# Mixture-of-experts layer: shared-expert blocks of 4, 4, 4, 2 tiles ahead and 4, 4, 4, 4, 2 behind, and expert rows combined on two engines

**Profiler page.** How to read it: one execution, slowest core, us unless ns; L and a number is a source line. 1 busy time by engine, 2 the same in 40 slices (tenths; PEclk the granted TensorE clock), 3 DMA queues, 4 the chain that set the end, 5 groups by cost and what they waited for, 6 DMA issues and landing times. The chain is left out here.

```text
span 933.0 us, 19337 instructions
## 1 busy us (share of the span) xinstructions
PE 800.8 (86%) x7159; PEld 692.2 (74%) x7159; DVE 643.4 (69%) x1335; ACT 449.5 (48%) x934; POOL 467.6 (50%) x650
## 2 busy tenths in 40 slices
PE   3255458999999999999895896999999999999985
PEld 3255446677777777776565686999999999998864
DVE  6999456788889888978636773646556456463895
ACT  4212021676776666666552332556556565554320
POOL 1999132335544556655576906266566565623000
PEclk9566677799999999999987897999999999999998
DMA  9432379757676556666110202434434445311672
GB/s 320 194 70 47 70 148 178 97 83 99 103 103 91 82 82 83 95 88 91 30 60 23 94 1 84 123 126 128 165 128 151 140 131 169 126 35 51 205 254 90
DMA packets 98900, 103.53 MB, mean 111 GB/s; under 512 B 26264, under 2 KB 89336, under 8 KB 98808
## 3 DMA queue, kind: packets, MB, share of 16 engines
q1 hardware_dynamic: 90696, 80.92, 40.2%
q0 software_dynamic: 7680, 20.98, 6.8%
q10 hardware_dynamic: 432, 0.39, 0.2%
HBM read 45.02 MB, written 31.46 MB: 82 GB/s over the span
## 5 line engine op out<-in xcount | busy, mean ns | idle before, releaser
L1661 PE MATMUL bank<-xt,split 128*128 128x320 f32 (+3 forms) x1440 | 250.2, 331 | 9.6 <-DVE hf L1873 4.9
L1661 PEld LDWEIGHTS bank<-xt,split 128*128 128x128 f32 (+1 forms) x1440 | 223.3, 182 | 26.0 <-DVE hf L1873 6.9
L916 DVE TENSOR_REDUCE mx<-bank 128x2 f32<-128x512 f32 x256 | 164.7, 686 | 41.7 <-PE bank L1078 41.2
L1873 DVE TENSOR_TENSOR hf<-bank,sg 128x320 f32<-128x320 f32 (+3 forms) x120 | 63.1, 526 | 141.7 <-ACT sg L1767 139.6
L849 ACT ACTIVATE pr<-bank 128x512 f32<-128x512 f32 x256 | 139.6, 598 | 39.0 <-PE bank L1082 37.9
L1690 PE MATMUL bank<-split,hid 128*128 128x256 f32 (+1 forms) x1008 | 127.2, 286 | 6.8 <-DVE h_tok L1906 6.8
L1690 PEld LDWEIGHTS bank<-split,hid 128*128 128x128 f32 (+1 forms) x1008 | 123.9, 192 | 7.7 <-issue 7.0
L1922 POOL DMA_INDIRECT pair_rows_scratch<-yb,pair_of x80 | 78.2, 978 | 101.4 <-ACT yb L1787 81.9
L1767 ACT ACTIVATE sg<-bank 128x320 f32<-128x320 f32 (+3 forms) x120 | 56.1, 468 | 129.7 <-PE bank L1661 126.7
L1915 POOL DMA_INDIRECT xg<-y_scratch,row_of x80 | 91.3, 1141 | 53.9 <-issue 23.8
L1078 PE MATMUL bank<-split 48*128 48x256 f32 x512 | 103.1, 316 | 15.8 <-DVE mx L916 9.6
(11 more groups left out here) (210 smaller groups left out, 1308.4 us busy)
## 6 DMA issues: line engine op xcount, KB each, us to landing
split<-raw SPq DMA_DIRECT2D x189, 128.0 KB, 4.9
pair_rows_scratch<-zero SPq DMA_DIRECT2D x4, 2048.0 KB, 15.5
raw<-pair_rows_scratch SPq DMA_DIRECT2D x32, 256.0 KB, 3.6
raw<-in_L_ffn_w_gate_dram SPq DMA_DIRECT2D x16, 352.0 KB, 3.5
raw<-in_L_ffn_w_up_dram SPq DMA_DIRECT2D x16, 352.0 KB, 4.3
h_scratch<-h_out SPq DMA_DIRECT2D x32, 128.0 KB, 2.8
y_scratch<-y SPq DMA_DIRECT2D x16, 256.0 KB, 2.9
raw<-in_L_ffn_w_down_dram SPq DMA_DIRECT2D x16, 256.0 KB, 4.4
```

What stands on the lines that cost most here:

```text
L916: nc.vector.tensor_reduce(mx[:, :, 2 * j + k], psum[S1B + k].rearrange("p (t s) -> p t s", t=QT), AX.X, ALU.max).then_inc(s1_max, 1)
L1661: last = mm(psum[bank + q % 2][0:FW[f], 0:cw], gu[:, l, dt, g, f * P:f * P + FW[f]], x_view(i, r)[:, dt, c0:c0 + cw], start=(m == 0), stop ...
L1873: TT(hf[0:FW[f], q % 2, 0:cw], psum[UB + q % 2][0:FW[f], 0:cw], sg[0:FW[f], q % 2, 0:cw], ALU.mult).then_inc(hf_ready, 1)
```

**Starting point.**

| what | us |
|---|---|
| median of 3 runs | 937.6 |
| profiled execution, its own time | 934.8 |
| its span | 933.0 |
| PE busy (share of the span) | 800.8 (86%) |
| DVE busy | 643.4 (69%) |
| POOL busy | 467.6 (50%) |
| gate and up of a shared block: 36 matmuls of 128x512 (at 845.80) | 8.54 |
| down of a shared block: 36 matmuls of 128x256 (at 868 to 872.4) | 4.45 |
| down of an expert: 45 matmuls of 128x256 (at 854.18) | 5.53 |
| one combine operation of VectorE, 128x256, x64 | 0.483 |
| TensorE's waits for VectorE's product (L1873), 863 to 933 us: 3 waits | 4.5 |
| reads of result rows: 32 of 256 KB, issue to landing | 3.6 |
| stores of the output: 8 of 512 KB, issue to landing | 4.4 |

**Reference program.**

```python
# N = 4096 tokens, E = 16 experts, K = 2 per token, C = 640 slots per expert, F = 352
vals, idx = jax.lax.top_k(softmax(x_tokens @ router_w + router_b), K)
vals = vals / (jnp.sum(vals, axis=-1, keepdims=True) + 1e-09)
expert_inputs = jnp.zeros((E, C, d)).at[idx_flat, pos_c].add(x_pair)
expert_outputs = jax.vmap(_mlp)(expert_inputs, w_gate, w_up, w_down)   # silu(h@wg) * (h@wu) @ wd
gathered = expert_outputs[idx_flat, pos_c] * (vals_flat * within)[:, None]
output_tokens = gathered.reshape(N, K, d).sum(axis=1)
return x + _mlp(x, sw_gate, sw_up, sw_down) + output_tokens
```

**Modification.** The same 32 tiles of the shared expert go in blocks of 4, 4, 4 and 2 ahead of the experts and 4, 4, 4, 4 and 2 behind. The row list is still made in the third block. The last expert's down product is placed after the first third of the next block's gate-and-up product instead of after all of it, and so is the copy of its rows by ScalarE. The two rows of a token are neighbours in the table (pair number 2 x token + choice, before: choice x 4096 + token), so that a read takes 2 KB in a piece instead of 1 KB. Tiles 0 to 15 are combined by GpSimd (one product of 128x512 and two sums of 128x256 a tile), tiles 16 to 31 by VectorE as before; the reads alternate between the two halves, in the same 8 buffers, and the last four tiles are stored as two pieces of two tiles.

```diff
 
         def done(ins):
             ins.then_inc(self.const, 1)
@@ -1337,12 +1338,14 @@
...
         base = self.SHIFT + self.E * self.CAP
         link(V.tensor_tensor(v, bank, v, ALU.add))
         link(TS(a, v, 0.0, None, ALU.is_equal))
-        link(STT(out=b, in0=self.iota_s, scalar=self.ids[:, 0, 0:1], in1=a, op0=ALU.add, op1=ALU.mult))
+        link(STT(out=b, in0=self.iota_s, scalar=self.first[:], in1=a, op0=ALU.add, op1=ALU.mult))
         link(STT(out=a, in0=a, scalar=base + self.PAIRS, in1=v, op0=ALU.mult, op1=ALU.add))
         link(V.tensor_tensor(a, a, b, ALU.add))
         link(TS(pair_of, a, -1.0, None, ALU.add))
-        TS(row_of, pair_of, self.PAIRS // 2 - 1, None, ALU.bitwise_and).then_inc(done, 1)
...
-    FIRST = 3
+    BLOCKS = (4, 4, 4, 2), (4, 4, 4, 4, 2)
+    FIRST = len(BLOCKS[0])
...
-
-    UNITS = ([("s", n) for n in range(FIRST)] + [("e", n) for n in range(E)]
-             + [("s", n) for n in range(FIRST, T // 4)])
+    POOLED = T // 2
+    STORE_AFTER = {16: 0, 24: 1}
+    STORE_LAST = (2, 4, 3, 5, 6)
+
+    sizes = BLOCKS[0] + BLOCKS[1]
+    shared = [("s", sum(sizes[:k])) for k in range(len(sizes))]
+    UNITS = shared[:FIRST] + [("e", n) for n in range(E)] + shared[FIRST:]
     NU = len(UNITS)
...
-    NT = [NS if is_expert(i) else 4 for i in range(NU)]
-    COLS = [[(0, CAP // 2), (CAP // 2, CAP // 2)] if is_expert(i) else [(0, 4 * P)] for i in range(NU)]
+    NT = list(BLOCKS[0]) + [NS] * E + list(BLOCKS[1])
+    COLS = [[(0, CAP // 2), (CAP // 2, CAP // 2)] if is_expert(i) else [(0, NT[i] * P)] for i in range(NU)]
...
@@ -1665,6 +1674,8 @@
                     if is_expert(i) and is_expert(i + 1):
                         for k in TURN.get(j, ()):
                             turn(i + 1, k)
+                    if i == LAST + 1 and j == 0:
+                        down(LAST)
...
-                if i:
+                if i and i - 1 != LAST:
                     down(i - 1)
...
-                    t0 = 4 * P * UNITS[i][1]
-                    A_(x_view(i, 0), y_t[:, :, t0:t0 + 4 * P], ACT.Copy).then_inc(x_hi, 1)
+                    t0 = P * UNITS[i][1]
+                    A_(x_view(i, 0), y_t[:, :, t0:t0 + NT[i] * P], ACT.Copy).then_inc(x_hi, 1)
...
+            def rows_out(i):
+                n = UNITS[i][1]
+                for j in range(R[i]):
+                    q = DN[i] + j
+                    act.wait_ge(d_ps, q + 1)
+                    if j == 0 and n:
+                        act.wait_ge(sent[(n - 1) % 2], 16 * NS * ((n - 1) // 2 + 1))
+                    w = min(2, NS - 2 * j)
+                    A_(yb[:, 2 * j:2 * j + w].rearrange("p s d -> p (s d)"), psum[DB + q % 2][:, 0:w * D],
+                       ACT.Copy).then_inc(yb_ready, 1)
...
+                        if i == LAST + 1 and j == 0:
+                            rows_out(LAST)
...
+                if i and is_expert(i - 1) and i - 1 != LAST:
+                    rows_out(i - 1)
...
             def combine(t):
-                k = t % YG
-                dve.wait_ge(yg_in[k], 16 * (t // YG + 1))
+                n = 2 * (t - POOLED) + 1
+                k = n % YG
+                dve.wait_ge(yg_in[k], 16 * (n // YG + 1))
                 ht = h_tok[:, t]
                 for m in range(2):
                     STT(out=ht, in0=yg[:, k, m], scalar=gate[:, m, t:t + 1], in1=ht, op0=ALU.mult,
                         op1=ALU.add).then_inc(comb, 1)
-                    dve.wait_ge(comb, 2 * t + m + 1)
+                    dve.wait_ge(comb, 2 * (t - POOLED) + m + 1)
...
-                        if (i, j) == (FIRST - 1, 2):
+                        if (i, j) == (FIRST - 2, 2):
                             dve.wait_ge(router.list_ps, T // router.QT)
                             router.indices(link, list_bank, pair_of[:], row_of[:], rows_ready)
...
                         if i > LAST + 1:
-                            upto = T * max(FT * (i - LAST - 2) + j - 1, 0) // (FT * (NU - LAST - 2) - 2)
+                            upto = min((T - POOLED) * (FT * (i - LAST - 2) + j) // (FT * (NU - LAST - 2) - 2),
+                                       T - POOLED)
                             if upto > done:
                                 dve.wait_ge(h_done, added)
-                            for t in range(done, upto):
+                            for t in range(POOLED + done, POOLED + upto):
                                 combine(t)
                             done = upto
...
-                        t0 = 4 * UNITS[m][1] + 2 * j
+                        t0 = UNITS[m][1] + 2 * j
...
+            link = Chain(pool, pool_chain).link
+            for t in range(POOLED):
+                k = 2 * t % YG
+                pool.wait_ge(yg_in[k], 16 * (2 * t // YG + 1))
+                ht, rows = h_tok[:, t], yg[:, k]
+                link(G.tensor_tensor(rows, rows, gate[:, :, t:t + 1].to_broadcast([P, 2, D]), ALU.mult))
+                if t % 2 == 0:
+                    pool.wait_ge(h_done, t // 2 + 1)
+                link(G.tensor_tensor(ht, ht, rows[:, 0], ALU.add))
+                G.tensor_tensor(ht, ht, rows[:, 1], ALU.add).then_inc(comb_pool, 1)
...
-            y2_v = y2_dram[0:2 * NTOK].rearrange("(m t p) d -> t p m d", m=2, p=P)
+            y2_v = y2_dram[0:2 * NTOK].rearrange("(t p m) d -> t p m d", m=2, p=P)
...
-            def store(g):
-                sp.wait_ge(comb, 8 * g + 8)
-                sp.wait_ge(h_done, 2 * g + 2)
-                sp.dma_start(o_v[:, 4 * g:4 * g + 4], h_tok[:, 4 * g:4 * g + 4]).then_inc(out_st, 16)
-
-            for t in range(T):
-                if t >= YG:
-                    sp.wait_ge(comb, 2 * (t - YG) + 2)
-                sp.dma_start(yg[:, t % YG], y2_v[t]).then_inc(yg_in[t % YG], 16)
-                if t % 4 == 3 and t >= YG + 3:
-                    store(t // 4 - 2)
-            for g in range(T // 4 - 2, T // 4):
-                store(g)
-            sp.wait_ge(out_st, 16 * (T // 4))
+            def store(t0, t1):
+                if t0 < POOLED:
+                    sp.wait_ge(comb_pool, t1)
+                else:
+                    sp.wait_ge(comb, 2 * (t1 - POOLED))
+                    sp.wait_ge(h_done, t1 // 2)
+                sp.dma_start(o_v[:, t0:t1], h_tok[:, t0:t1]).then_inc(out_st, 16)
+
+            for n in range(T):
+                if n >= YG:
+                    if n % 2:
+                        sp.wait_ge(comb, n - YG + 1)
+                    else:
+                        sp.wait_ge(comb_pool, (n - YG) // 2 + 1)
+                sp.dma_start(yg[:, n % YG], y2_v[POOLED + n // 2 if n % 2 else n // 2]).then_inc(yg_in[n % YG], 16)
+                if n in STORE_AFTER:
+                    g = STORE_AFTER[n]
+                    store(4 * g, 4 * g + 4)
+            for g in STORE_LAST:
+                store(4 * g, 4 * g + 4)
+            for t in range(T - 4, T, 2):
+                store(t, t + 2)
+            sp.wait_ge(out_st, 16 * (T // 4 + 1))
```

More of the change, by code:

```diff
@@ L1304, in __init__ @@
         self.rw, self.rb = right("rw", [P, self.DT, E]), right("rb", [P, E])
-        self.ids = right("ids", [P, 2, T])
+        self.ids, self.first = right("ids", [P, 2, T]), right("first", [P, 1])
         self.pmod, self.column = right("pmod", [P, 2, T]), right("column", [P, 2, T])
@@ L1317, in __init__ @@
                       "sums_ps", "pos_ready", "slot_ready", "rows_hot", "rows_hot_2", "list_ps", "y_stored"))
-    CONST = 11
+    CONST = 13
     def row_pair(self, a, b):
@@ L1332, in constants @@
         isl, ids = whole[:, 2 * P:2 * P + self.NSLOT], whole[:, 3 * P:3 * P + 2 * self.T]
+        first = whole[:, E:E + 1]
         def done(ins):
@@ L1339, in constants @@
         done(G.iota(isl, pattern=[[P, self.NSLOT]], base=-(1 << 17) - E * self.CAP, channel_multiplier=0))
-        done(G.iota(ids.rearrange("p (m t) -> p m t", m=2), pattern=[[self.PAIRS // 2, 2], [P, self.T]], base=1,
-                    channel_multiplier=1))
+        done(G.iota(ids.rearrange("p (m t) -> p m t", m=2), pattern=[[1, 2], [2 * P, self.T]], base=1,
+                    channel_multiplier=2))
+        done(G.iota(first, pattern=[[1, 1]], base=1, channel_multiplier=1))
         done(G.memset(self.ones, 1.0))
         done(G.memset(self.run[:, 0], 0.0))
-        pool.wait_ge(self.const, 6)
+        pool.wait_ge(self.const, 7)
         done(G.tensor_copy(self.em, em))
+        done(G.tensor_copy(self.first[:], first))
         done(G.tensor_copy(self.iota_p, ip))
@@ L1485, in indices @@
         link(TS(pair_of, a, -1.0, None, ALU.add))
-        TS(row_of, pair_of, self.PAIRS // 2 - 1, None, ALU.bitwise_and).then_inc(done, 1)
+        TS(row_of, pair_of, 1, self.PAIRS // 2 - 1, ALU.logical_shift_right, ALU.bitwise_and).then_inc(done, 1)
 class ExpertWeights:
@@ L1611, in experts @@
         yg_in, comb, out_st = [sem(f"yg_in{k}") for k in range(YG)], sem("comb"), sem("out_st")
+        comb_pool, pool_chain = sem("comb_pool"), sem("pool_chain3")
         def need(eng, done, n):
```

(4 more changed lines are left out.)

**Estimate beforehand.** TensorE was taken to bound both stretches; 8 us ahead of the experts and 13 us behind sum to 21 us, TensorE ending near 907, and GpSimd's last stores may add 2 or 3 us. Predicted 917 us, range 911 to 926.

**Effect.** New time over old: 0.9899, so faster.

The changed kernel takes 929.76 us, the median of 20 runs (921.15 to 935.74), against 937.39 us, the median of 20 runs of the kernel before (931.67 to 942.59, and one of 2,496.94). The ratio is 0.9899 with a 95% interval of 0.9873 to 0.9925: faster by about 1%, where 2% was forecast. The ratio leaves out the runs of a slower state of the chip, three of them of the changed kernel.

What follows compares the result with a forecast made beforehand.

Steps and rivals of the forecast that it cites:

- the price of VectorE's part: Behind the experts: VectorE keeps 32 combines, about 16.5 us in four blocks, near 11 us a block against TensorE's 13.
- The step ahead of the experts: Block of two tiles, about 6.7 us, covers the row wait; experts end about 2 us sooner, 6.3 us leaves behind: 8 us.
- One part of the sum: Ahead of the experts: first 48 matmuls of expert 0 take 10.05 us where the same take 7.20 us later.
- 6.3 us of moved work: Shared work gone from behind the experts, 6.3 us of the 8 us gain forecast from the block ahead.
- 13 us of waits and clock for the split: Behind the experts: TensorE's waits of 11.3 us and most of the 2.2 us of low clock go.
- GpSimd's own time: Combining behind the experts: near 2.9 us a tile, 16 tiles 46 us, ending near 907, level with TensorE.
- The prediction's own way to the other side: GpSimd and VectorE hold each other up: 4.8 us a GpSimd tile, about 942 us; slower by over 0.5%: 0.03.

**Why the prediction missed: the front held, the relief of VectorE did not.**

**Main cause.** The change was forecast to save 21 us (937.6 to 917) and saved about 1% (929.76 against 937.39 us, the medians of 20 runs each). The missing part is that VectorE did not get relief from having half of its combine operations taken away: each that stayed took 831 ns instead of 483, because GpSimd was at the same time running sums and products that read SBUF, and the two engines held each other up. With GpSimd's arithmetic left out, and nothing else changed, VectorE's operation was back at 483 ns and the kernel took 918.78 us; with GpSimd kept busy by memsets, which write SBUF and read nothing, 917.31 us. The stretch behind the experts (from the start of the down product of expert 14, the last but one, to the end of TensorE's last matmul) is 88.5 us before, 80.5 us with the change and 69.2 us in both of these kernels: 11.3 us are lost to the two engines holding each other up.

**The step that failed** is the price of VectorE's part: that it "keeps 32 combines, about 16.5 us", which with its other work is near 11 us a block against TensorE's 13, so that TensorE's waits go. It took the duration of an operation from a stretch in which GpSimd did nothing. The runs showed 26.6 us of combines, and about 4 us more on the low halves (816 instead of 680 ns for one of 128x512, 1,079 instead of 689 for 96x512, 1,870 instead of 1,220 for 128x1024). VectorE was busy 58.3 us of the stretch, against 43.2 with GpSimd's arithmetic left out: 15 us more. From 865 to 922 us it was busy 52.0 of 57 us. TensorE waited 7.4 us for its products, and nothing for them with GpSimd's arithmetic left out. The rest of the 11.3 us is lower clock: the last down product of four tiles took 5.63 us at a granted clock of 0.76, against 4.43 us, and the whole stretch was at 0.96 of the full 2.4 GHz against 1.00.

**The step ahead of the experts held.** It said that a block of two tiles fills the wait for the fetched rows, that the experts end about 2 us sooner, and that 6.3 us of work is gone from behind them. The wait of 5.89 us went. From the down product that follows the third block's gate-and-up product to that of expert 14 the kernel took 280.8 us instead of 282.4, with two more tiles finished: 1.6 us sooner. Over all profiles it was 279.2 to 280.8 us in the four with the new blocks and 281.9 and 282.4 us in the two with the old ones. The stretch with the new blocks and all combining on VectorE was 83.2 us, against 88.5 before: 5.3 us. One part of the sum was too large: the first 48 matmuls of expert 0 were to come down from 10.05 to 7.20 us and took 8.81 (granted clocks 0.69, 1.00 and 0.81), after TensorE had again stood 2.2 us around the transposes.

**Without that, the tail would have come out as forecast, by two errors that cancel.** Forecast was 6.3 us of moved work and 13 us of waits and clock for the split, 19.3 us; with GpSimd's arithmetic left out the stretch shrank by 88.5 - 69.2 = 19.3 us. The parts are 5.3 us (88.5 to 83.2, with the new blocks, the earlier down product and the new row layout) and 14.0 us (83.2 to 69.2, combining taken from VectorE at no cost to it). Each is off by 1 us, so the exact agreement of the sum is luck. The earlier reads came too: the first was issued 19.3 us after the start of the down product of expert 14, before it was 24.6 us.

**GpSimd's own time was about right.** Forecast was 2.9 us a tile; its three groups add up to (20.3 + 14.9 + 14.1) / 16 = 3.1 us. It too was held up (its sums took 880 to 929 ns, 740 when VectorE was quiet), but it was through at 916.7 us, ahead of TensorE at 924.2.

**The prediction's own way to the other side** named the two engines holding each other up, but priced it on GpSimd alone (4.8 us a tile, and VectorE waiting for reads), as the strongest case of a slower kernel, for which it gave 3 in 100. The holding up happened; it was VectorE's operations that grew, GpSimd's chain did not become the limit, and more than half of the gain went, not all.

**The trace of before showed it.** In the attention stage a VectorE operation with both inputs in SBUF ran at times beside GpSimd's work, and its eight instances spread fourfold (duration ns, min/median/max). Three of them, and what GpSimd ran beside them (nothing at 309.55):
```profile
L1388 DVE TENSOR_TENSOR xg<-xg x8: 281/314/1114, 302.7 to 524.4; 128x128 f32<-128x128 f32 x8
```
```profile
302.62 1.04 POOL L701 TENSOR_TENSOR xn<-h_tok,mv 128x512 f32<-128x512 f32 x1 [1.20 <-PE bank L1050]
302.69 1.11 DVE L1388 TENSOR_TENSOR xg<-xg 128x128 f32<-128x128 f32 x1
...
309.55 0.28 DVE L1388 TENSOR_TENSOR xg<-xg 128x128 f32<-128x128 f32 x1
...
469.93 0.78 POOL L1452 TENSOR_SCALAR xg<-xg,column,ids 128x80 f32<-128x80 f32 x1
470.00 0.28 DVE L1388 TENSOR_TENSOR xg<-xg 128x128 f32<-128x128 f32 x1
```
The first started 0.07 us after GpSimd's two-input operation and ended 0.14 us after it; the one at 388.56 (1.10 us) did the same. Beside GpSimd's comparisons with one tensor input, which read SBUF too, the operation took 0.28, 0.34 and 0.38 us (at 470.00, 520.20 and 524.44). So the large price stands beside GpSimd's two-input arithmetic, and it can't be carried over to everything that GpSimd reads; what makes the difference was not tested.

Instances of one shape that differ by a factor of four are the sign to ask what the other engine does meanwhile. The Trainium skill states the rule in "SBUF — State Buffer", section "Who interferes with whom": a VectorE instruction with two SBUF inputs contends with a GpSimd instruction that reads SBUF, and not with one that only writes it. These runs agree where GpSimd's instruction has two inputs: 831 ns beside sums and products, 482 ns beside memsets, and operations with a PSUM input at 686 ns either way. Its section "Summary: rules for kernel authors" adds that the one that comes second is blocked until the first is through; the row at 302.69 agrees within 0.14 us, and those beside the comparisons do not show it.

**What the parts are worth.** The kernel with the new blocks and all combining left on VectorE took 930.29 us (0.9923 of before, 0.9894 to 0.9952); with the combining split and the old blocks 935.09 us (0.9976, 0.9944 to 1.0008). Most of the gain is that of the new blocks: with the split kept, the stretch behind the experts is 86.0 us with the old ones and 80.5 with the new. The split adds 2.7 us there (83.2 to 80.5, one profile of each kernel), too little to show in the times. What the earlier down product and the new row layout give alone was not tried.

**What to carry to other kernels.**

Before moving elementwise work from VectorE to GpSimd, look where both engines' operands lie: where VectorE's operations have two SBUF inputs and GpSimd runs sums or products of two SBUF operands, expect them to hold each other up, and price VectorE's remaining operations as they run beside GpSimd (here 1.7 times as long), not as read in a quiet stretch. Here VectorE's work with one input in PSUM, and GpSimd's work that only writes, went side by side. A gap that waits on a fetch is filled well by a small piece of independent work, here two tiles, and that gain needed no engine to become faster.

**What the runs showed of the hardware.**

- VectorE's 128x256 combine with two SBUF inputs took 483 ns alone, 831 ns mean (467 to 1,153) beside GpSimd's sums and products, 482 ns beside GpSimd's memsets. GpSimd's 128x256 sum took 740 ns alone and 880 to 929 ns mean beside VectorE.
- A VectorE 128x128 operation with two SBUF inputs took 0.28 us alone, 1.11 and 1.10 us beside a GpSimd subtraction of two 128x512 operands that had just started, and 0.28 to 0.38 us beside GpSimd's one-input comparisons.
- A memset of 128x512 took GpSimd 526 ns, where its product of the same size took 1,050 ns when VectorE was quiet.
- The time at which the same code reached the end of the row list differed among profiles of these kernels from 559.6 to 570.1 us, at mean granted clocks of 0.918 to 0.900. The stretch behind the experts, measured from a matmul inside it, took 69.2 us both with GpSimd's arithmetic left out and with memsets in its place, where the whole spans of the same two kernels were 921.2 and 916.0 us.
